# The attention's strip loops written out: every strip of every batch with constant numbers

### What is the reference?

```python
# tokenizer: windows of 4x4 tokens on a 56x56 map, 16 images, 256 channels, 8 heads
qkv = xt @ w1.T + b1                        # roll by 2, split into windows
wei = einsum('bhijpe,bhijqe->bhijpq', Q, K) / scale + pos + masks   # row mask in the last row of windows
h = (softmax(wei) @ V) @ w2.T + b2
h = concatenate([cls_tok, h], axis=1)       # 3137 tokens
# linear attention, 4 heads of 32, with 4 memory keys and values
q, k, v = split(rmsnorm(layernorm(h), g_pre) @ w_qkv)
q = softmax(q, over the head's 32) * SCALE
k = softmax(k, over all tokens of the batch)
context = einsum('bhdn,bhen->bhde', k, v)
h = h + rmsnorm(context applied to q @ w_out + b_out, g_out) + layernorm(h)
# feed-forward on the top half of the tokens of each image, by a routing weight
h = h + scatter(w_sel * (gelu(sel @ w1 + b1) @ w2 + b2)) + layernorm(h)
```

### What does the change do?

All of the loops in `schedule` are replaced by one Python loop, which is run while the program is built. For each step number F it works out the image, the row within it, the buffer of the pair, and the stages that are on. Every step is thus a stretch of straight code on each engine, with constant addresses and constant semaphore values. The bodies of the engines are not touched; where they ask whether a number is a Python integer, the answer is now always yes. Selection and feed-forward keep their loops.

```diff
-    late = (("pre", 5), ("out", 6), ("fin", 7))
-    for f in range(6):
-        body(f, 0, f, f % 2, {n for lag, n in enumerate(stages) if f >= lag})
-    with eng.Fori(6, NWR - 1, 2) as i:
-        body(i, 0, i, 0, every)
-        body(i + 1, 0, i + 1, 1, every)
-    for i in range(8):
-        body(NWR + i, 1, i, i % 2, every | {n for n, k in late if i >= k} | ctx(i))
-    every = every | {"pre", "out", "fin"}
-    with eng.Fori(8, NWR - 1, 2) as i:
-        body(i + NWR, 1, i, 0, every)
-        body(i + (NWR + 1), 1, i + 1, 1, every)
-    with eng.Fori(2, NB - 1) as b:
-        base = eng.snap(b * NWR)
-        for i in range(NWR):
-            body(base + i, b, i, i % 2, every | ctx(i))
-    for i in range(NWR):
-        body(NS - NWR + i, NB - 1, i, i % 2, every | ctx(i))
-    for i in range(8):
-        body(NS + i, NB, i, i % 2, {n for lag, n in enumerate(stages) if i < lag} | {"pre", "out", "fin"} | ctx(i))
-    with eng.Fori(8, OUTLAG - 3, 2) as i:
-        body(i + NS, NB, i, 0, {"pre", "out", "fin"})
-        body(i + (NS + 1), NB, i + 1, 1, {"pre", "out", "fin"})
-    body(NS + OUTLAG - 2, NB, OUTLAG - 2, 0, {"pre", "out", "fin"})
-    body(NS + OUTLAG - 1, NB, OUTLAG - 1, 1, {"out", "fin"})
-    body(NS + OUTLAG, NB, OUTLAG, 0, {"fin"})
+    for F in range(NS + OUTLAG + 1):
+        b, i = (F // NWR, F % NWR) if F < NS else (NB, F - NS)
+        on = {n for lag, n in enumerate(stages) if lag <= F < NS + lag}
+        on |= {n for n, lag in (("pre", OUTLAG - 1), ("out", OUTLAG), ("fin", OUTLAG + 1))
+               if lag <= F < NS + lag}
+        body(F, b, i, F % 2, on | (ctx(i) if b else set()))
```

### What does the profiler show before the change?

How to read it: one execution, slowest core, us unless ns; L and a number is a source line. 1 busy time by engine, 2 the same in 40 slices (tenths; PEclk the granted TensorE clock), 3 DMA queues, 4 the chain that set the end, 5 groups by cost and what they waited for, 6 DMA issues and landing times. The chain is left out here.

```text
span 4904.2 us, 137101 instructions
## 1 busy us (share of the span) xinstructions
PE 4168.4 (85%) x46573; PEld 3957.1 (81%) x46797; DVE 3487.0 (71%) x10519; ACT 2653.0 (54%) x6598; POOL 2090.0 (43%) x3261
## 2 busy tenths in 40 slices
PE   5998889889888888888898898995125999999999
PEld 5887888878788888878888887884115999999999
DVE  5677878777777777767787787875376666666665
ACT  3566767767666676666677676775201222222222
POOL 1134444444444444434444454444302555555554
PEclk9999999999999999999999999997556999999999
DMA  2235445445444444544444554552201222222222
GB/s 65 57 67 74 86 69 90 76 76 83 71 84 73 79 76 79 81 69 81 74 87 79 78 88 73 88 85 51 53 0 40 45 45 45 45 45 45 46 45 40
DMA packets 326141, 322.79 MB, mean 66 GB/s; under 512 B 104916, under 2 KB 318584, under 8 KB 325240
## 3 DMA queue, kind: packets, MB, share of 16 engines
q1 hardware_dynamic: 234136, 212.30, 27.3%
q0 software_dynamic: 37616, 51.37, 6.5%
q10 hardware_dynamic: 53760, 51.39, 3.8%
HBM read 83.43 MB, written 128.89 MB: 43 GB/s over the span
## 5 line engine op out<-in xcount | busy, mean ns | idle before, releaser
L70 PE MATMUL bank<-xph,aw1h 128*128 128x224 f32 x2688 | 794.0, 295 | 8.9 <-POOL xpl L500 6.4
L1445 ACT ACTIVATE hT<-p_h,b 128x256 f32<-128x256 f32 x784 | 329.0, 471 | 805.6 <-PE p_h L72 805.6
L72 PE MATMUL bank<-xph,aw1l 128*128 128x224 f32 x2688 | 753.8, 280 | 10.3 <-issue 10.1
L71 PE MATMUL bank<-xpl,aw1h 128*128 128x224 f32 x2688 | 755.9, 281 | 6.1 <-issue 6.0
L500 POOL TENSOR_TENSOR xpl<-xw,xph 128x448 fp32r<-128x448 f32 x225 | 297.6, 1323 | 955.0 <-ACT xph L552 913.4
L514 POOL TENSOR_TENSOR h<-ou,s 112x512 f32<-112x512 f32 x224 | 286.9, 1281 | 649.2 <-DVE qs L913 561.2
L70 PEld LDWEIGHTS bank<-xph,aw1h 128*128 128x128 f32 x2688 | 532.9, 198 | 21.1 <-issue 13.6
L71 PEld LDWEIGHTS bank<-xpl,aw1h 128*128 128x128 f32 x2688 | 533.3, 198 | 8.5 <-issue 8.0
L72 PEld LDWEIGHTS bank<-xph,aw1l 128*128 128x128 f32 x2688 | 532.7, 198 | 2.4 <-issue 2.2
L70 PE MATMUL p_h<-xh,w1h 128*128 128x256 f32 x1568 | 445.7, 284 | 4.6 <-DVE xl L63 4.6
L53 POOL TENSOR_TENSOR pdot<-pdot 1x1 f32<-1x1 f32 x966 | 188.6, 195 | 604.9 <-DMA out_h<-ym,ix 217.3
(11 more groups left out here) (282 smaller groups left out, 14321.5 us busy)
## 6 DMA issues: line engine op xcount, KB each, us to landing
xw<-in_xw SPq DMA_DIRECT2D x225, 224.0 KB
kblk<-klin SPq DMA_DIRECT2D x896, 56.0 KB
vblk<-vlin SPq DMA_DIRECT2D x896, 56.0 KB, 2.0
x_scratch<-x SPq DMA_DIRECT2D x224, 224.0 KB
out_h<-bs ACTq DMA_DIRECT2D x224, 224.0 KB
w_scratch<-wsv SPq DMA_DIRECT2D x224, 0.9 KB
xg<-x_scratch,ix POOLq DMA_INDIRECT x196, 2.8
out_h<-ym,ix POOLq DMA_INDIRECT x196, 3.9
```

What stands on the lines that cost most here:

```text
L70: nc.tensor.matmul(out, sh, mh, start=start, stop=False)
L71: nc.tensor.matmul(out, sh, ml, start=False, stop=False)
L72: return nc.tensor.matmul(out, sl, mh, start=False, stop=stop)
L1445: ins = nc.scalar.activation(hT[:, hb, :], P_H[n][:, m * 256:(m + 1) * 256], ACT.Gelu_apprx_tanh, bias=b1[:, hb:hb + 1])
```

### How long did it take before?

| | before |
|---|---|
| time, median of 3 runs | 4895.75 us (4875.24 to 4925.64) |
| profiled execution: time, span | 4906.03 us, 4904.2 us |
| busy TensorE, VectorE, ScalarE, GpSimd | 85%, 71%, 54%, 43% of the span |
| instructions in the profile | 137101 |
| instruction traffic of the DMA queues q8 and q14 | 5.13 MB and 2.59 MB |
| DMA traffic in all | 322.79 MB |

### What was expected?

TensorE was taken as the attention's fullest engine, with v's transposes giving the pace. 182 strips times 1.35 us is 245 us, counted as 205 us; 4895.75 - 205 = 4691 us, so 4690 us was predicted, range 4635 to 4810 us.

### Faster or slower?

The kernel now needs 3.9% less time.

The changed kernel takes 4711.35 us (median of 4 runs, 4706.82 to 4729.79) against 4898.43 us (4 runs, 4875.24 to 4925.64) for the kernel before: a ratio of 0.961, with a 95% interval of 0.957 to 0.965. That is 187 us less. In a later comparison on another chip it took 4680.87 us against 4855.60 us, a ratio of 0.964 (0.961 to 0.968).

A forecast was written before the change was run, and what follows sets the result against it.

The forecast's parts named there:

- Taking the last image, which was written out before too, as a sample of the new form: Attention: the written last batch does the same work per strip, at 13.71 us against 15.06 us in the loop.
- the fall of TensorE's busy time: Attention: TensorE busy 12.75 us a strip written out against 13.16 us looped, its granted clock 0.99 against 0.97.
- The sum: Attention: 13 looped batches of 14 strips, 182 strips times 1.35 us, give 245 us, of which 205 us is counted.
- The discount to five sixths: Attention gain: one batch is a small sample, so about five sixths of 245 us is counted, 205 us.
- The short loops of the first two batches add little: Start of the attention: writing out the first two batches' short loops adds little gain; no size given.
- the stretch from the last transpose to the feed-forward: After the attention: the time there doesn't change.
- These engines hand strips to each other, so such stops add up along the chain: Batch loop turns: unexplained stops, 12 each on TensorE (26.3 us), ScalarE (44.6 us) and VectorE (35.2 us), add up.
- The rival: Attention: instruction fetching makes the stops; 2.9 us every third strip gives about 5110 us; slower by over 1%: chance 0.06.

### Why was the prediction right, and where it missed?

The forecast was 4690 us with a range of 4635 to 4810 us and a chance of 0.86 of faster by over 1%; it came to 4711.35 us, 3.9% faster.

**The main cause.** The kernel is faster mainly because ScalarE no longer runs images 2 to 14 in a loop: with ScalarE alone kept in it, and all else written out, the kernel took 4838.90 us against 4720.08 us with no such loop. That is 119 us of the 185 us by which the kernel before (4904.85 us) was slower on that chip. The largest part that was isolated is the jump, at the end of each image, back over a whole image's code. Thirteen jumps over about as much code put alone into the written-out code of ScalarE, forward and with constant numbers, made it 73.4 us slower (4754.29 against 4680.87 us), 5.6 us each; the loop makes twelve, so some 68 us of the 174.7 us that the change was worth on that chip. In its trace ScalarE stood at them for 3.0 to 7.0 us at its first exponential with nothing to wait for, and the strip there took 19.5 us in place of 12.8 us. A loop of two turns around one empty instruction at the same places cost nothing (4720.08 us, ratio 0.965 to the kernel before): it is the far jump, not the branch. With the 13 far jumps one of the queues that carry instructions made 233 transfers in place of 207, two more for each jump, and with the 13 short loops 208. The Trainium skill, "Runtime: NRT & Kernel Launch", section "Instruction fetch mechanics", states that instruction memory is filled in sequence and that a taken branch to a target outside the part held there stalls until the target is fetched. The trace agrees with that: ScalarE stopped for 0.6 us at most at the short jumps and for 2.8 us at least at the far ones, and only the far ones moved more instructions.

**Taking the last image, which was written out before too, as a sample of the new form: right in direction.** The loop's 15.06 us a strip became 14.06 us, where the sample had 13.71 us. The prediction also put the fall of TensorE's busy time, from 13.16 to 12.75 us a strip, down to its granted clock of 0.97 against 0.99; by these rounded values the clock makes 0.27 of the 0.41 us. After the change it was busy for 12.89 us a strip at 0.98.

**The sum: right in kind, mis-sized.** It took 1.35 us a strip (15.06 less 13.71 us) times the 182 strips of the loop, 245 us, and kept 205 us. The gain was 1.00 us a strip, and images 2 to 14 became 179.5 us shorter (13 times 13.8 us). The step that was off is the sample: the last 15 intervals ran at 13.71 us in that one execution, at 13.90 us after the change, and at 13.3 to 14.3 us over the traces of all the kernels tried, which all have them written out. The discount to five sixths had no row behind it and was too small by 26 us for these images. That the total was missed by only 18 us, 205 against 187 us, is in part luck: some 17 us were gained elsewhere, for which the sum had nothing.

**"The short loops of the first two batches add little": the term was too small, and one was left out.** Up to image 2 the transposes gained 7.2 us, and the stretch from the last transpose to the feed-forward, which the prediction took to be unchanged, 9.5 us (one execution of each). In it lies the drain of the pipeline, which had a loop of pairs too; that this loop is the reason was not tried alone. Together they are 17 us, a tenth of the gain.

**"These engines hand strips to each other, so such stops add up along the chain": wrong for the jumps that were tried.** Far jumps on all five engines cost the same as on ScalarE alone, 4754.16 against 4754.29 us, though ScalarE and TensorE both stopped at them (49.3 and 23.7 us at twelve). The strip at the turn took 19.8 us with ScalarE alone looped and 19.8 us with all engines looped. The reading is that the engines jump at about the same time and that the longest stop, ScalarE's, covers the others. For whole loops, with their register numbers, the time isn't that of ScalarE's alone: all engines looped took 66 us more than ScalarE alone (4904.85 against 4838.90 us), of which the 17 us above are other loops. The prediction gave TensorE's stop of 2 to 3 us first, as that of the fullest engine, and for ScalarE the wait of a later instruction (44.6 us); it left out the one ahead of ScalarE's first, 3.3 to 4.6 us at each turn. Looped alone TensorE cost 33 us and ScalarE alone 119 us (4752.83 and 4838.90 against 4720.08 us). ScalarE's first instruction of the body, an exponential, feeds VectorE and stands near the head of the strip's chain of work, so that its stop is the strip's; this last is argued from the order of the work, the costs are measured. With ScalarE's loop gone, VectorE's stops of up to 4.0 us came out from behind it.

**The register numbers cost as well.** With register numbers for 12 images and only one jump back the kernel took 4766.49 us, 46 us above the constant one on that chip, of which one far jump is 6 us. The prediction named this arithmetic and gave it no term of its own. On which engine it costs is not settled. An image without the interval at the turn took 183.9 us with constants, 181.3 us with TensorE alone looped, 186.6 us with ScalarE alone looped, and 187.4 us with register numbers on all engines, all on one chip. With register numbers on ScalarE alone, in two turns, the kernel's ratio to the one before was 0.976, where constants gave 0.964. Both point to ScalarE and not to TensorE; but each image time is of one execution, and that TensorE's is below that of the constants shows how much such times scatter.

**The rival, that the stops are the fetching of instructions and that straight code stops more often: half of it.** That ScalarE's stops come with fetches the far jumps do show (two more transfers each). That straight code stops more often is not borne out: ahead of one of its instructions GpSimd has 17 stops of at most 2.9 us in one execution of the changed kernel and 6 in another, where the kernel before had 11, and the pace is 1.00 us a strip better. The change moved less instruction traffic, 6.68 MB against 7.72 MB.

**What stays open.** The far jumps alone (68 us for 12), the register numbers (40 us for 12 images, so some 43 us for 13) and the gain at the two ends of the attention (17 us) make 128 of the 175 us; the three terms come from three chips, so this is an estimate. The other 47 us or so are not accounted for. It may be that they belong to jumps and register numbers together, in engines that all turn: the kernel before has second stops a few instructions behind the turn, 12 on ScalarE (44.6 us) and 12 on VectorE (35.2 us), most of it at the turns, and the kernel with constant numbers and far jumps on all engines doesn't have them in this form. What makes them wasn't tried. Nor was any distance between a few instructions and 560, nor VectorE or GpSimd alone in the loop; and TensorE's far jump went over the same 560 instructions, while its own code of an image is several times as long.

### What carries over to other kernels?

Where several engines run one long loop body and hand work to each other, look at the strip that lies across the turn: if it is longer than its neighbours and the engines there wait for nothing that the profile shows, each turn costs at least about that difference (here 20.4 against 13 us at 12 turns, half of the gain), and writing the turns out, or putting more work into one turn, takes it away. Two turns of six images, with the short loops and the other images written out, already gave three quarters of the gain (138 of 185 us). The engine to begin with needn't be the fullest one: here it was the one whose first instruction of the body releases another engine, though that this is why was not tried.

### What was not expected of the hardware?

- Where ScalarE alone had far jumps, it stopped for either 3.0 to 3.9 us or 5.5 to 7.0 us: of twelve read in one execution, five were of the longer kind; the thirteenth, the first in time, was 4.3 us. With far jumps on all engines its stops were 2.8 to 4.9 us, and TensorE's 1.5 to 2.8 us.
- A far jump on ScalarE brought two more transfers of instructions (233 against 207 for thirteen jumps), and a short loop at the same places one in all (208). In each of the thirteen stops a transfer of 8 KB on that queue began, 1.5 to 2.0 us before the end of the seven shorter stops, 2.9 us before the end of the one of 4.3 us, and 3.7 to 5.2 us before the end of the five longer ones.
- Far jumps of five engines at about the same time cost no more than ScalarE's alone: 4754.16 against 4754.29 us.
- Three chips gave the same kernel 4904.85, 4845.19 and 4855.60 us, differences of up to a third of the effect studied; the ratios of the changed kernel, 0.961 and 0.964, agree.
